# Input tiles loaded one iteration earlier, two PSUM banks for the second projection, and the last two batches' residuals held in raw1

## The edit

- The first four x tiles of a batch are loaded one iteration earlier, in slots 14, 16, 17 and 19, as soon as the tiles that held their places have been transposed; the four adjacency tiles move from slot 0 to slots 20 to 23 of the same iteration index.
- The second projection alternates between `proj_ps` and `xtr_ps` in every iteration (before: in the last layer-1 iteration only), with the waits that this needs: a block waits for the copy of the block two before it.
- The residuals of the last two batches have places of their own in `raw1`, which layer 1 no longer needs then: 16 loads at slot 24 of iteration 7, and 16 bias additions behind them; the loads no longer wait for stores.
- For the last batch ScalarE's scaling of `v2` comes before the copy of the row of factors, and that row is turned one slot earlier; `judge` moves from slot 9 of the last iteration to slot 34, `decide` from 33 to 38.

Only declarations of semaphores are left out of the diff.

```diff
     L_FOLD2 = T
     L_CHAIN2 = 0
     L_GROW2 = 8
-    L_JUDGE = 9
+    L_JUDGE = S1 + 2
+    L_X = (14, 16, 17, 19)
+    L_ADJ = (20, 21, 22, 23)
+    L_LAST_RESIDUALS = 24
     L_HIGH2 = 7
     L_LOW2 = 16
     L_P2 = 3 * T
     L_CHAIN2_LAST = S1 + 4
-    L_GROW2_LAST = S1 + 6
+    L_GROW2_LAST = S1 + 5
 
     g1_rows = nc.dram_tensor("g1_rows", (H, N), F32).ap()
     g2_rows = nc.dram_tensor("g2_rows", (1, N), F32).ap()
...
 
                 return isinstance(i, int) and i == B - 1
 
+            def is_late(b):
+
+                return isinstance(b, int) and b >= B - 2
+
+            def y_tile(b, d):
+
+                if is_late(b):
+                    k = b - (B - 2)
+                    return raw1[:, d, k * D:(k + 1) * D]
+                return y[:, d % XR, :]
+
             def v2_buffers(i):
 
                 return (v2_last, v2s_last) if isinstance(i, int) and i == B else (v2[:], v2s)
...
 
             def proj2_bank(i, n):
 
-                return xtr_ps if ends(i) and n % 2 == 1 else proj_ps
+                return xtr_ps if n % 2 == 1 else proj_ps
 
             def mask_slot(i, s):
...
             @block.sync
             def _(sp):
                 def load_x(b, n, i):
-                    if not first(i, 0) or n >= XR:
+                    if not first(b, 1) or n >= XR:
                         hold(sp, xtr_done, b * T + n - XR + 1)
                     sp.dma_start(x_t[:, n % XR, :], x[b, n * P:(n + 1) * P, :]).then_inc(x_loaded[n % XR], 16)
...
                     hold(sp, out_stored[d % XR], 16 * (2 * b + d // XR + 1))
                     sp.dma_start(y[:, d % XR, :], x[b, d * P:(d + 1) * P, :]).then_inc(res_loaded[d % XR], 16)
 
+                def load_late_residual(b, d):
+
+                    sp.dma_start(y_tile(b, d), x[b, d * P:(d + 1) * P, :]).then_inc(late_loaded[b - (B - 2)], 16)
+
                 def store_y(b, d):
                     hold(sp, y_ready, b * T + d + 5)
-                    sp.dma_start(out[b, d * P:(d + 1) * P, :], y[:, d % XR, :]).then_inc(out_stored[d % XR], 16)
+                    sp.dma_start(out[b, d * P:(d + 1) * P, :], y_tile(b, d)).then_inc(out_stored[d % XR], 16)
 
                 def body(i, par):
                     l1, l2, nxt = has(i)
...
                             q = 2 + L // T
                             hold(sp, p1_ready, i * S1 + (q - 1) * T)
                             load_G1(i, q)
-                        if nxt and L == 0 and not first(i, 0):
-                            for s in range(AR):
-                                load_adj(i + 1, s, i)
+                        if not split and nxt and L == 0 and not first(i, 0):
                             for n in range(XR):
                                 load_x(i + 1, n, i)
+                        if split and L in L_X and i + 2 < B:
+                            load_x(i + 2, L_X.index(L), i)
+                        if nxt and L in L_ADJ and not first(i, 0):
+                            load_adj(i + 1, L_ADJ.index(L), i)
+                        if ends(i) and L == L_LAST_RESIDUALS:
+                            hold(sp, v1_ready, B * T)
+                            for k in range(2):
+                                for d in range(T):
+                                    load_late_residual(B - 2 + k, d)
                         for n in range(XR, T):
                             if nxt and L == proj1_slot(i, n - XR)[1] + 1:
                                 load_x(i + 1, n, i)
...
                             hold(sp, g1_stored, 16 * (i + 2))
                             for q in range(2):
                                 load_G1(i + 1, q)
-                        if l2 and L in range(L_P2 + 3, L_P2 + 3 + XR):
+                        if ends(i) and L == L_GROW2_LAST:
+                            share_G2(B)
+                        if l2 and not is_late(i - 1) and L in range(L_P2 + 3, L_P2 + 3 + XR):
                             load_residual(i - 1, L - L_P2 - 3, i)
                         for s in range(AR, T):
                             if nxt and L == mask_slot(i, s - AR):
                                 load_adj(i + 1, s, i)
-                        if ends(i) and L == L_GROW2_LAST + 1:
-                            share_G2(B)
                         d = L - S1 - 2
                         if l2 and 0 <= d < T:
                             store_y(i - 1, d)
-                            if d >= 1 and d - 1 + XR < T:
+                            if not is_late(i - 1) and d >= 1 and d - 1 + XR < T:
                                 load_residual(i - 1, d - 1 + XR, i)
 
                 def start():
...
                     pe.wait_ge(x_loaded[n % XR], 16 * (2 * b + n // XR + 1))
                     if not first(i, 0) or n >= 1:
                         pe.wait_ge(xT_ready, b * T + n)
+                    if n == 0 and not first(i, 1):
+                        pe.wait_ge(v2_raw, i * T)
                     for c in range(KC):
                         last = nc.tensor.transpose(xtr_ps[:, c * P:(c + 1) * P], x_t[:, n % XR, c * P:(c + 1) * P], ident[:])
                     last.then_inc(xtr_done, 1)
...
                         pe.wait_ge(w2_ready, 1)
                     if n % GB == 0:
                         pe.wait_ge(hT_ready, i * GROUPS + ((H - 1) * T + n) // GB + 1)
-                    if ends(i) and n >= 1:
+                    if n >= 2:
                         pe.wait_ge(v2_raw, i * T + n - 1)
-                    elif n >= 1:
-                        pe.wait_ge(v2_raw, i * T + n)
+                    elif has(i)[2] and n == 1:
+                        pe.wait_ge(xT_ready, (i + 2) * T)
                     elif has(i)[2]:
                         pe.wait_ge(v1_raw, (i + 2) * T)
                     else:
...
 
                 def layer_norm(i, d):
                     act.wait_ge(shift_ready, (i - 1) * T + d + 5)
-                    nc.scalar.activation(y[:, d % XR, :], y[:, d % XR, :], ACT.Identity, bias=rstd[:, d % 4, 0:1],
+                    nc.scalar.activation(y_tile(i - 1, d), y_tile(i - 1, d), ACT.Identity, bias=rstd[:, d % 4, 0:1],
                                          scale=rstd[:, d % 4, 1:2]).then_inc(y_ready, 1)
 
                 def exponents2(i):
...
                     act.wait_ge(proj2_done, i * T + n + 1)
                     if n == 0 and not first(i, 1):
                         act.wait_ge(v2_ready, i * T)
-                    if ends(i) and n >= 1:
+                    if n >= 1:
                         act.wait_ge(v2_raw, i * T + n)
                     if split:
                         nc.scalar.activation(squares[:, 0:D], bank[:, 0:D], ACT.Square, accum_out=norms[:, 2, n:n + 1])
...
                             exponents2(i)
                         if ends(i) and L == L_CHAIN2_LAST + 1:
                             exponents2(B)
+                            for n in range(T):
+                                finish_v2(B, n)
                         if l1 and l2 and L == L_GROW2 + 1:
                             copy_grow2(i)
-                        if ends(i) and L == L_GROW2_LAST:
+                        if ends(i) and L == L_GROW2_LAST + 1:
                             copy_grow2(B)
-                            for n in range(T):
-                                finish_v2(B, n)
                         if nxt and L == L_CHAIN1 + 4:
                             act.wait_ge(clamped1, 2 * (i + 2))
                             nc.scalar.activation(E1[:], aC[:], ACT.Exp).then_inc(E1_ready, 1)
...
                     pool.wait_ge(res_loaded[d % XR], 16 * (2 * b + d // XR + 1))
                     nc.gpsimd.tensor_tensor(y[:, d % XR, :], y[:, d % XR, :], bias2[:], ALU.add).then_inc(res_biased, 1)
 
+                def bias_late_residual(b, d):
+                    nc.gpsimd.tensor_tensor(y_tile(b, d), y_tile(b, d), bias2[:], ALU.add).then_inc(late_biased, 1)
+
                 def body(i, par):
                     l1, l2, nxt = has(i)
                     for L in range(SLOTS + 1):
                         if l2 and 1 <= L - S1 <= T:
                             inverse_deviation(i - 1, L - S1 - 1)
-                        if l2 and 0 <= L - (S1 - 1) < T:
+                        if ends(i) and L == L_LAST_RESIDUALS + 1:
+                            for k in range(2):
+                                pool.wait_ge(late_loaded[k], 16 * T)
+                                for d in range(T):
+                                    bias_late_residual(B - 2 + k, d)
+                        if l2 and not is_late(i - 1) and 0 <= L - (S1 - 1) < T:
                             bias_residual(i - 1, L - (S1 - 1))
 
                 def start():
...
 
                     q = (i - 1) * T + d + 1
                     dve.wait_ge(rden2_ready, q)
-                    dve.wait_ge(res_biased, q)
-                    nc.vector.scalar_tensor_tensor(out=y[:, d % XR, :], in0=acc[d % 4][:, 0:D], scalar=rden2[:, d % 4:d % 4 + 1],
```

(14 more changed lines are left out.)

## The program it belongs to

```python
def gat_layer(x, mask, W, a_src, a_dst, bias, concat):
    xl = (x @ W).reshape(B, N, H, F)
    asrc = jnp.einsum('bnhf,hf->bnh', xl, a_src)
    adst = jnp.einsum('bnhf,hf->bnh', xl, a_dst)
    e = jax.nn.leaky_relu(asrc[:, :, None, :] + adst[:, None, :, :], NEG_SLOPE)
    e = jnp.where(mask[..., None], e, NEG_INF)
    attn = jax.nn.softmax(e, axis=1)
    out = jnp.einsum('bsdh,bshf->bdhf', attn, xl)
    ...
mask = (adj > 0) | jnp.eye(N, dtype=bool)[None]
h = jax.nn.elu(gat_layer(x, mask, W1, att_src1, att_dst1, b1, concat=True))
h = gat_layer(h, mask, W2, att_src2, att_dst2, b2, concat=False)
x = _layernorm(x + h, axis=-1)
```

## The kernel as it stood

| what | before |
|---|---|
| median time | 931.26 us |
| the profiled execution | 932.68 us, span 930.9 us, mean granted TensorE clock 0.95 of full speed |
| busy: TensorE matmul / weight load | 806.0 us (87%) / 735.8 us (79%) |
| busy: VectorE / ScalarE / GpSimd | 716.3 us (77%) / 568.5 us (61%) / 176.9 us (19%) |
| chain that ended last, by engine | PE 48%, DVE 21%, issue 9%, ACT 8%, DMA 5%, POOL 5% |
| transfers, median from issue to landing | adj 5.6 us, x_t 6.0 us, G 4.3 us, y from x 2.2 us, out from y 1.7 us |
| bias added to a residual, GpSimd | 915 ns each, 64 times |

### Its profile

The page is one execution under the profiler, slowest core; times in us unless marked ns, Lnnn a source line. Parts: engine busy times, 40 slices in busy tenths (PEclk is TensorE's granted clock), DMA queues, the critical chain, the costliest instruction groups (busy, mean ns, idle before and its releaser), DMA issues.

```text
span 930.9 us, 24674 instructions
## 1 busy us (share of the span) xinstructions
PE 806.0 (87%) x9409; PEld 735.8 (79%) x9409; DVE 716.3 (77%) x1588; ACT 568.5 (61%) x1781; POOL 176.9 (19%) x263
## 2 busy tenths in 40 slices
PE   3479978999989997999979999799979999999491
PEld 2368957898878987898878988789878988988471
DVE  5797678798867988588967989579866988991471
ACT  2656775867558674777638775685738765653301
POOL 0000000102600053001611045010620027102333
PEclk9779989999989999999989999899999999999786
DMA  8231044204250325204151032403151041300211
GB/s 263 94 140 45 1 137 137 82 3 153 62 201 19 104 80 166 86 3 149 58 176 53 29 139 94 165 11 127 63 193 53 2 155 58 98 2 6 80 42 59
DMA packets 45583, 83.52 MB, mean 90 GB/s; under 512 B 5584, under 2 KB 31888, under 8 KB 45456
## 3 DMA queue, kind: packets, MB, share of 16 engines
q1 hardware_dynamic: 45456, 81.84, 26.4%
HBM read 73.27 MB, written 8.55 MB: 88 GB/s over the span
## 4 chain that ended last, share of the span: by engine, by line
PE 48%; DVE 21%; issue 9%; ACT 8%; DMA 5%; POOL 5%; SPq 2%; POOLq 0%; ACTq 0%; DVEq 0%
PE proj_ps L516 10%; PE acc L550 9%; PE acc L552 9%; PE acc L551 9%; DVE p L898 7%; DVE p L905 5%; DMA x_t<-in_x_dram 4%; PE proj_ps L492 4%; PE misc_ps L492 3%; POOL rstd L846 2%; PE xtr_ps L466 2%; PE htr_ps L500 2%; DVE hT L918 1%; POOL rstd L844 1%; PE acc L492 1%
## 5 line engine op out<-in xcount | busy, mean ns | idle before, releaser
L550 PE MATMUL acc<-v,p 128*128 128x129 f16 (+1 forms) x2560 | 514.2, 234 | 11.7 <-DVE p L898 10.8
L552 PE MATMUL acc<-v,p 128*128 128x129 f16 (+1 forms) x2560 | 513.6, 233 | 0.0
L551 PE MATMUL acc<-v,p 128*128 128x129 f16 (+1 forms) x2560 | 513.5, 233 | 0.0
L898 DVE SCALAR_TENSOR_TENSOR p<-G,ug,mask 128x1024 f32<-128x1024 f32 x256 | 327.1, 1279 | 1.2 <-DMA G<-g_rows 0.8
L550 PEld LDWEIGHTS acc<-v,p 128*128 128x128 f16 x2560 | 255.9, 100 | 21.5 <-issue 13.4
L551 PEld LDWEIGHTS acc<-v,p 128*128 128x128 f16 x2560 | 255.0, 100 | 15.3
L552 PEld LDWEIGHTS acc<-v,p 128*128 128x128 f16 x2560 | 253.5, 99 | 7.5
L853 POOL TENSOR_TENSOR y<-y,bias 128x256 f32<-128x256 f32 x64 | 58.3, 915 | 389.2 <-DMA y<-in_x_dram 386.0
L652 ACT ACTIVATE z<-acc,rden 128x128 f32<-128x128 f32 x256 | 90.9, 366 | 60.8 <-DVE rden L910 59.1
L516 PE MATMUL proj_ps<-w,hT 128*128 128x258 f32 x480 | 118.5, 390 | 10.0 <-ACT raw L773 6.7
L516 PEld LDWEIGHTS proj_ps<-w,hT 128*128 128x128 f32 x480 | 88.1, 193 | 26.2 <-ACT raw L773 8.1
(11 more groups left out here) (114 smaller groups left out, 1024.5 us busy)
## 6 DMA issues: line engine op xcount, KB each, us to landing
adj<-in_adj_dram SPq DMA_DIRECT2D x64, 512.0 KB, 5.6
G<-g_rows SPq DMA_DIRECT2D x40, 512.0 KB, 4.3
x_t<-in_x_dram SPq DMA_DIRECT2D x64, 128.0 KB, 6.0
y<-in_x_dram SPq DMA_DIRECT2D x64, 128.0 KB, 2.2
out_dram<-y SPq DMA_DIRECT2D x64, 128.0 KB, 1.7
hT<-in_L_gnn_W_dram SPq DMA_DIRECT2D x2, 256.0 KB, 2.9
w<-in_L_gnn_W_dram SPq DMA_DIRECT2D x1, 512.0 KB, 8.2
p<-in_L_gnn_att_src_dram SPq DMA_DIRECT2D x1, 256.0 KB, 4.6
```

Of the source, the lines that this page charges most:

```text
L550: nc.tensor.matmul(dst, p_hi, v_lo, start=(s == 0), stop=False)
L551: nc.tensor.matmul(dst, p_hi, v_hi, start=False, stop=False)
L552: return nc.tensor.matmul(dst, p_lo, v_hi, start=False, stop=(s == T - 1))
L898: nc.vector.scalar_tensor_tensor(out=p[:, (par + u) % 2, s, :], in0=G1[:, u % 2, :], scalar=ug1[:, par, 0, s * H + u:s * H + u + 1], in1=m ...
```

## Timing with the edit

The edit saved 4.4% of the run time.

The changed kernel takes 890.6 us (889.59 to 891.21, 4 runs) against 931.75 us of the kernel before in the same comparison: a ratio of 0.9557, 95% interval 0.9541 to 0.9574. The profiled execution of the changed kernel has a span of 889.4 us, 41.5 us less than before.

A forecast was written before the change was run, and what follows sets the result against it. The prediction took TensorE to bound a middle iteration, with 100.60 of 109 us in matmuls. Its terms summed as 30 + 4 + 8 + 2 = 44 us, so 931 - 44 = 887 us, range 872 to 905.

The forecast's parts named there:

- The x tiles: Middle iterations: loading tiles an iteration ahead removes TensorE's wait for x tiles, 37.7 us in seven waits; 30 us taken.
- the queue: At slot 0: x tiles stand behind 2 MB of adjacency tiles, TensorE's largest wait, 37.7 us in seven waits.
- The second bank: Second projection: two banks remove the wait for the copy of the block before, 6.7 us in six waits; 4 us taken.
- The gap before the last products: TensorE's standstill from 872 to 886.9 us: residuals at hand and judging moved leave about 6 us; 8 us taken.
- The last stage: Last stage, 44.1 us: loads behind stores and bias additions go, judging enters TensorE's path; 2 us net gain.
- The way to no gain: Adjacency tiles in slots 20 to 23 delay slot 32's factor rows and VectorE by over 5.4 us per iteration; 935 us.

## Review

### Why the prediction was right, and which of its steps were not

**The main cause.** The kernel became 41 us faster (931.75 to 890.6 us, ratio 0.9557, 0.9541 to 0.9574) because TensorE, which sets the pace of the middle iterations (busy for 97.7 of 101 us in one of them), no longer waits in them for the x tiles of the next batch. With the loads of the x tiles and of the adjacency tiles both put back to slot 0, and all else as changed, the kernel took 924.33 us: 33.7 of the 41 us are theirs. The prediction forecast 887 us in a range of 872 to 905 us; the total and its main mechanism held, several of its terms did not.

**The x tiles: 30 of 37.7 us forecast, 34.7 us measured in iterations 2 to 6.** That the two are near each other is luck, as the base was misread and a term left out. Of the 37.7 us of waiting in the trace before, 10.3 us are the first wait of the program, which no earlier iteration can take away (9.4 us of it are still there). Of the other six waits, 27.3 us, none is left. The prediction kept back 7.7 us because the chain of layer 2's factor row had run partly beneath the wait; TensorE's waits for that row hardly grew (1.8 to 2.2 us in all). Only in iteration 0 did another wait take the place of the old one: 3.7 us for the copy of the x tile instead of 2.5 us for the tile itself. What the prediction did not count is TensorE's clock. During each of the five waits in iterations 2 to 6 the granted clock fell from 1.00 to 0.50, the lower of its two levels, and the work behind the wait ran at it: the stretch from the first transposition to the first projection took 4.75 to 6.12 us with the wait ahead of it and 3.28 us without, 11.5 us more in the five. With the five waits of 24.8 us that makes 36.3 us, and these iterations became 34.7 us shorter. The other 1.6 us were lost somewhere else in them; with the adjacency tiles alone put back to slot 0 they were 36.4 us shorter than before, so it seems to come with moving both groups of loads. On such a wait the Trainium skill, "TensorE: Matmul & The Clock Gate", section "HAM oscillation — how this bites in real kernels", says that a loop with a wait for a transfer in every round can pay for the clock anew in every round. The trace agrees: 0.50 behind the waits before, and a mean of 1.00 over a whole middle iteration after.

**Why the tiles were late.** The prediction named the queue, 2 MB of adjacency tiles ahead of 512 KB of x, and that is shown (a factor tile of 512 KB stands there too): with the x tiles at slot 0 as before but the adjacency tiles moved away the kernel took 888.09 us, with the adjacency tiles at slot 0 and the x tiles moved 888.66 us. Either move alone is enough. While TensorE waited, the DMA engines were full at 354 to 406 GB/s.

**The second bank: 4 of 6.7 us forecast.** Too much, though for the reason that the prediction gave, that hT, the input of the second projection, is hardly earlier than needed: half of the wait only became a wait for hT, 3.2 us. The six waits all lie in iteration 0, and the later iterations gain nothing (iterations 2 to 6 took 501.8 us with one bank and 501.9 us with two). With one bank again the kernel took 892.55 us, 2 us more, which the noise does not let one tell from nothing (ratios 0.9576 and 0.9557 with overlapping intervals).

**The gap before the last products: 8 us forecast, 8.3 us measured.** Right, and mainly for the reason given, the last residual that came late. TensorE's wait fell from 13.3 to 6.2 us; with the residuals in the ring of four tiles again it was 13.0 us although the judging stayed moved. From the last transposition of z to the first product it was 38.7 us before, 38.2 us with the ring again and 30.5 us as changed: 7.7 us are the residuals'. The judging took 0.8 us of the chain before (884.70 to 885.52 us), so its move can hardly have given more; no run left the judging in its old place with the residuals at hand.

**The last stage: 2 us forecast, 3.9 us measured** (44.0 to 40.1 us). The judging does hold TensorE there, for 1.8 us; the loads behind stores and the additions that went were worth more than I took: with the residuals in the ring again the stage took 45.0 us, 4.9 us more.

**What the prediction left out.** The additions that left the end went to the middle of iteration 7, where VectorE sets the pace (busy for all of 781 to 799 us). While GpSimd did its 16 additions, VectorE's products took 1.66 us instead of 1.27 us and its low parts 0.95 us instead of 0.48 us. TensorE, which needs their results, stood still for 5.2 us, with its clock at 0.50 when it resumed (791 to 795 us): 7.4 us lost in that iteration. With those additions held back until VectorE had made its weights, and nothing else altered, the kernel took 881.89 us, 8.7 us less than as changed. So the total came out near the forecast by luck, as misses of both signs met in it: the x tiles and the last stage gave more than was taken for them, the second bank less, and the additions took 7.4 us.

**The way to no gain** that the prediction named, adjacency tiles delaying the factor rows, did not come about: VectorE waited for a factor row 0.7 us in all, as against 0.8 us before.

**The account.** 2.0 us up to iteration 2 (the second projection of iteration 0 lies there; the first one began only 0.2 us earlier) and 34.7 us in iterations 2 to 6, less 7.4 us in iteration 7, plus 8.3 us in the gap and 3.9 us in the last stage: 41.5 us, the difference of the two spans.

### What to carry to other kernels

A small transfer that an engine will soon wait for should not stand behind large ones that are wanted later; either of the two may move. Before a wait is priced, split its total by time: here 10.3 of 37.7 us belonged to the start and all of a 6.7 us wait to one iteration, and waits of 4.3 to 5.5 us on TensorE cost 1.5 to 2.8 us more each because of the clock behind them. Such a price differs from one wait to the next: take it from all of them, not from one. Work moved off the end of a program lands somewhere: see which engine sets the pace there, and whether the two slow each other.

### What the runs showed of the hardware

GpSimd's float32 additions and VectorE's two-input operations in SBUF slowed each other: products 1.27 to 1.66 us, low parts 0.48 to 0.95 us, 16 additions 11.37 to 18.69 us. The size of this was not expected; that it exists stands in the Trainium skill, "SBUF — State Buffer", section "SBUF: two separate sides", which tells of a pair of ports that VectorE and GpSimd share, and by which one of them is blocked for the whole of the other's instruction. The runs agree that both lose. They do not show a full exclusion: at the times without the other engine 7 products, 7 low parts and the 16 additions come to 8.9 + 3.3 + 11.4 = 23.6 us, and together they were done in 19.8 us.

TensorE's clock was still at 1.00 when each of the five waits of 4.3 to 5.5 us began and at 0.50 when work resumed, so the price of such a wait, 1.5 to 2.8 us here, appears in the stretch behind it, among instructions that look busy.
